# Another order of the calls on every engine, other PSUM banks, and 20 filler products in place of 51

## The edit

No instruction's form is changed, apart from the engine that has it: the lists of calls of all four compute engines are in another order, some of the calls that either can take move between VectorE and GpSimd, the table of banks is another one, and there are 20 fillers in place of 51. On VectorE three more `gain`, three more `shift`, three more `third_part` and one more `final`, and one `first_rest`, three `style` and one `block_keys` less; GpSimd has the other side of each. Fillers ahead of the end of tile 0's scans are 14 in place of 31; those from tile 1 to the last scan are 1 in place of 20; and 5 stand in the last part, where none stood. The lists are cut here to the start, the end and GpSimd's whole.

```diff
@@ banks @@
-    'dt': (2,),
-    'fold': (4,),
-    'dsum': (2,),
-    'in': (0, 1, 5, 0, 3, 2, 3, 0),
-    'xcT': (6, 3, 1, 0, 1, 1, 2, 0),
...
+    'dt': (3,),
+    'fold': (0,),
+    'dsum': (0,),
+    'in': (6, 2, 2, 6, 2, 1, 1, 1),
+    'xcT': (5, 3, 1, 0, 1, 1, 2, 0),
...
@@ tensor @@
-            project_in(0); project_in(1); fold_dt(); convolve(0); fold_norm(); project_in(2); transpose_xc(0)
-            project_bc(0); convolve(1); sum_squares(); transpose_xc(1); project_bc(1); turn_bc(0)
-            project_gate(0); keep_busy(0, 10); weights(0, 0); weights(0, 1); keep_busy(0, 1); spread(0, 0)
-            keep_busy(0, 6); spread(0, 1); keep_busy(0, 6); spread(0, 2); turn_bc(1); convolve(2); spread(0, 3)
-            project_in(3); spread(0, 4); transpose_xc(2); project_bc(2); weights(1, 0); weights(1, 1)
-            spread(0, 5); keep_busy(0, 8); spread(0, 6); project_gate(1); spread(0, 7); read_out(0, 0)
-            read_out(0, 1); spread(1, 0); read_out(0, 2); read_out(0, 3); spread(1, 1); turn_bc(2)
-            transpose_y(0); spread(1, 2); convolve(3); spread(1, 3); project_in(4); spread(1, 4)
-            transpose_xc(3); project_bc(3); weights(2, 0); weights(2, 1); spread(1, 5); keep_busy(1, 1)
-            project_out(0); spread(1, 6); project_gate(2); spread(1, 7); read_out(1, 0); read_out(1, 1)
...
-            spread(7, 7); read_out(7, 0); scores(3); read_out(7, 1); read_out(7, 2); transpose_o(2)
-            read_out(7, 3); transpose_v(3); project_wu(2); transpose_y(7); transpose_p(3, 0); transpose_z(6)
-            transpose_p(3, 1); project_out(7); project_qk(6); transpose_xm(7); weigh_v(3); project_v(6)
-            transpose_o(3); transpose_z(7); project_wu(3); project_qk(7); project_v(7); scores(4)
-            transpose_v(4); scores(5); transpose_v(5); transpose_p(4, 0); transpose_p(4, 1); transpose_p(5, 0)
-            weigh_v(4); scores(6); transpose_p(5, 1); transpose_o(4); transpose_v(6); weigh_v(5); scores(7)
-            transpose_p(6, 0); transpose_v(7); transpose_o(5); transpose_p(6, 1); project_wu(4)
-            transpose_p(7, 0); weigh_v(6); transpose_p(7, 1); project_wu(5); transpose_o(6); weigh_v(7)
-            project_wu(6); transpose_o(7); project_wu(7)
+            project_in(0); project_in(1); fold_dt(); convolve(0); project_in(2); fold_norm(); transpose_xc(0)
+            project_bc(0); convolve(1); sum_squares(); keep_busy(0, 1); transpose_xc(1); keep_busy(0, 1)
+            turn_bc(0); project_in(3); project_bc(1); project_gate(0); weights(0, 0); keep_busy(0, 2)
+            weights(0, 1); spread(0, 0); keep_busy(0, 1); spread(0, 1); keep_busy(0, 1); turn_bc(1)
+            keep_busy(0, 3); spread(0, 2); convolve(2); spread(0, 3); spread(0, 4); keep_busy(0, 2)
+            transpose_xc(2); keep_busy(0, 2); weights(1, 0); weights(1, 1); spread(0, 5); keep_busy(0, 1)
+            project_bc(2); spread(0, 6); project_gate(1); spread(0, 7); read_out(0, 0); read_out(0, 1)
+            spread(1, 0); read_out(0, 2); read_out(0, 3); spread(1, 1); turn_bc(2); transpose_y(0); spread(1, 2)
+            convolve(3); spread(1, 3); project_in(4); spread(1, 4); transpose_xc(3); project_bc(3)
+            weights(2, 0); spread(1, 5); project_out(0); weights(2, 1); spread(1, 6); project_gate(2)
...
+            project_wu(1); transpose_o(2); transpose_v(3); spread(7, 7); read_out(7, 0); read_out(7, 1)
+            read_out(7, 2); read_out(7, 3); scores(3); transpose_y(7); project_wu(2); transpose_z(6)
+            project_out(7); transpose_p(3, 0); project_qk(6); transpose_xm(7); transpose_p(3, 1); project_v(6)
+            weigh_v(3); transpose_z(7); keep_busy(8, 1); project_qk(7); project_v(7); transpose_o(3)
+            keep_busy(8, 2); scores(4); keep_busy(8, 2); transpose_v(4); transpose_v(5); scores(5)
+            transpose_p(4, 0); project_wu(3); transpose_p(4, 1); transpose_p(5, 0); transpose_v(6); weigh_v(4)
+            scores(6); transpose_o(4); transpose_p(5, 1); scores(7); weigh_v(5); transpose_v(7)
+            transpose_p(6, 0); transpose_p(6, 1); project_wu(4); transpose_o(5); transpose_p(7, 0); weigh_v(6)
+            transpose_p(7, 1); project_wu(5); transpose_o(6); weigh_v(7); project_wu(6); transpose_o(7)
+            project_wu(7)
@@ scalar @@
-            diagonals(0); diagonals(1); diagonals(2); diagonals(3); squares_of_condition(); take_dt(); silu(0)
-            take_folds(); squares_of_weights(); normalise(0); silu(1); square_sum(0); first_part(0)
-            second_part(0); take_sums(); take_bc3(0); decay(0); bounds(0); normalise(1); silu_gate(0)
-            take_weights(0, 0); take_weights(0, 1); square_sum(1); first_part(1); second_part(1); take_bc3(1)
...
+            diagonals(0); diagonals(1); diagonals(2); diagonals(3); take_dt(); squares_of_condition(); silu(0)
+            squares_of_weights(); take_folds(); normalise(0); silu(1); first_part(0); square_sum(0)
+            second_part(0); take_bc3(0); decay(0); normalise(1); take_sums(); first_part(1); square_sum(1)
+            take_weights(0, 0); bounds(0); silu_gate(0); take_weights(0, 1); take_bc3(1); decay(1)
+            second_part(1); bounds(1); silu(2); normalise(2); first_part(2); take_weights(1, 0); square_sum(2)
...
@@ gpsimd @@
-            memory(); constants(); root_front(0); gain(pool, 0); norm(0); widen_bc(0); third_part(pool, 0)
-            root_front(1); spread_c(0); split_b(0); gain(pool, 1); lay_b(0); shift(pool, 1); norm(1)
-            first_rest(pool, 1); widen_bc(1); split_b(1); lay_b(1); spread_c(1); root_front(2); gain(pool, 2)
-            shift(pool, 2); norm(2); widen_bc(2); third_part(pool, 2); skip(pool, 2); split_b(2); lay_b(2)
-            spread_c(2); root_front(3); gain(pool, 3); shift(pool, 3); norm(3); first_rest(pool, 3); widen_bc(3)
-            skip(pool, 3); root_style(0); split_b(3); lay_b(3); spread_c(3); root_front(4); gain(pool, 4)
-            style(pool, 1); shift(pool, 4); norm(4); first_rest(pool, 4); widen_bc(4); third_part(pool, 4)
-            split_b(4); skip(pool, 4); lay_b(4); root_style(1); spread_c(4); root_front(5); gain(pool, 5)
-            style(pool, 2); shift(pool, 5); first_rest(pool, 5); norm(5); third_part(pool, 5); widen_bc(5)
-            root_style(2); skip(pool, 5); split_b(5); lay_b(5); spread_c(5); root_front(6); gain(pool, 6)
-            norm(6); third_part(pool, 6); widen_bc(6); skip(pool, 6); root_style(3); split_b(6); lay_b(6)
-            spread_c(6); style(pool, 4); root_front(7); root_style(4); gain(pool, 7); block_keys(pool, 0)
-            shift(pool, 7); block_keys(pool, 1); norm(7); block_keys(pool, 2); widen_bc(7); third_part(pool, 7)
-            skip(pool, 7); split_b(7); spread_c(7); lay_b(7); block_keys(pool, 3); root_style(5); root_style(6)
-            join(pool, 0); join(pool, 1); final(pool, 1); join(pool, 2); final(pool, 2); root_style(7)
-            block_keys(pool, 6); block_keys(pool, 7); final(pool, 4); final(pool, 5); join(pool, 6)
+            memory(); constants(); root_front(0); norm(0); widen_bc(0); root_front(1); split_b(0); lay_b(0)
+            norm(1); widen_bc(1); first_rest(pool, 1); spread_c(0); split_b(1); lay_b(1); root_front(2)
+            gain(pool, 2); shift(pool, 2); spread_c(1); first_rest(pool, 2); norm(2); widen_bc(2); spread_c(2)
+            skip(pool, 2); third_part(pool, 2); split_b(2); lay_b(2); root_front(3); gain(pool, 3)
+            shift(pool, 3); style(pool, 0); norm(3); widen_bc(3); first_rest(pool, 3); root_style(0); split_b(3)
+            lay_b(3); third_part(pool, 3); skip(pool, 3); spread_c(3); root_front(4); norm(4)
+            first_rest(pool, 4); widen_bc(4); root_style(1); split_b(4); lay_b(4); root_front(5); spread_c(4)
+            skip(pool, 4); style(pool, 2); gain(pool, 5); norm(5); root_style(2); widen_bc(5); skip(pool, 5)
+            split_b(5); lay_b(5); spread_c(5); root_front(6); style(pool, 3); gain(pool, 6); norm(6)
+            widen_bc(6); first_rest(pool, 6); skip(pool, 6); root_style(3); split_b(6); lay_b(6); style(pool, 4)
+            root_front(7); root_style(4); gain(pool, 7); block_keys(pool, 0); shift(pool, 7); norm(7)
+            spread_c(6); widen_bc(7); block_keys(pool, 1); split_b(7); third_part(pool, 7); spread_c(7)
+            lay_b(7); block_keys(pool, 2); style(pool, 5); skip(pool, 7); block_keys(pool, 3); root_style(5)
+            style(pool, 6); join(pool, 0); final(pool, 0); root_style(6); root_style(7); block_keys(pool, 5)
+            block_keys(pool, 6); join(pool, 3); block_keys(pool, 7); join(pool, 4); join(pool, 5)
+            final(pool, 5); final(pool, 6)
@@ vector @@
-            add_style(2); stats_front(0); bias_front(0); base_bc(0); take_bc(0); shift(dve, 0); skip(dve, 0)
-            first_rest(dve, 0); scale_b(0); stats_front(1); demodulate(); decays(0); bias_front(1); base_bc(1)
-            take_bc(1); skip(dve, 1); scan(0, 0); scale_b(1); scan(0, 1); scan(0, 2); third_part(dve, 1)
...
```

(129 more changed lines are left out.)

46 lines of the change are left out of this document (removed), and 26 rows, old and new, of the table BANKS.

## What the kernel has to compute

```python
# first layer (x: sequences x 64 x 256, t_emb: one row for each sequence)
xr, gate = split(x @ W_in.T); xr = xr + t_emb
xc = silu(causal_conv4(xr) + b_conv)
xn = layernorm(xc) * ln_g + ln_b
Bm, Cm, dt = split(xn @ W_xproj.T)
dt = tanh(dt @ W_dt.T + b_dt) * 0.01
Ad = 1 + dt * -tanh(A_log);  Bd = Bm * min(norm(xn), 1)
for t in range(64):
    h = clip(h * Ad[t][:, :, None] + Bd[t][:, :, None] * xn[t][:, None, :], -10, 10)
    y[t] = einsum('bd,bdh->bh', Cm[t], h)
x = x + ((y + D * xn) * silu(gate)) @ W_out.T
# second layer (s1, s2: halves of the style)
z = layernorm(x * s1)
q, k, v = z @ Wq.T * dq, z @ Wk.T * dk, z @ Wv.T * dv * s2      # dq...: one factor per output and sequence
o = softmax(q @ k.T / 4) @ v                                    # 16 heads of 16
x = x + (o @ Ww.T * dw + v @ Wu.T * du)
```

## Baseline

| | |
|---|---|
| time, median of 3 | 281.39 us (280.8 to 282.74) |
| profiled execution: its time, and the span of its slowest core | 280.06 us, 277.8 us |
| spans of the eight cores | 271.1 to 277.8 us |
| mean granted TensorE clock of the cores | 0.969 to 0.984 |
| TensorE products busy | 257.1 us (93%), 2275 products |
| VectorE busy | 200.8 us (72%) |
| ScalarE, GpSimd busy | 111.6 us (40%), 106.7 us (38%) |
| the recurrence on VectorE (L1149) | 126 records, 807 ns each, 101.7 us |
| filler products (L644) | 51, 14.1 us |
| DMA | 15.85 MB, mean 57 GB/s |

### Profiler output for the unedited kernel

The page is one execution under the profiler, slowest core; times in us unless marked ns, Lnnn a source line. Parts: engine busy times, 40 slices in busy tenths (PEclk is TensorE's granted clock), DMA queues, the critical chain, the costliest instruction groups (busy, mean ns, idle before and its releaser), DMA issues. The chain is left out here.

```text
span 277.8 us, 6465 instructions; the slowest of 8 cores (271.1 to 277.8 us)
## 1 busy us (share of the span) xinstructions
PE 257.1 (93%) x2275; PEld 193.0 (69%) x2275; DVE 200.8 (72%) x373; ACT 111.6 (40%) x263; POOL 106.7 (38%) x159
## 2 busy tenths in 40 slices
PE   0899996899999999999999999999999899959992
PEld 0899982774883885786687587387558649836892
DVE  5214354699899896796889878799888983494743
ACT  1745564233324234144223334363861124254820
POOL 4002338436644655717442644777000122050021
PEclk9999669999999999999999999999999999995999
DMA  5695270351612601601610270017000010000011
GB/s 109 164 291 151 59 110 20 87 73 38 112 23 58 107 9 47 117 12 28 116 32 2 65 107 1 21 39 115 3 0 2 1 41 21 0 19 2 2 30 47
DMA packets 18575, 15.85 MB, mean 57 GB/s; under 512 B 5984, under 2 KB 17376, under 8 KB 18416
## 3 DMA queue, kind: packets, MB, share of 16 engines
q1 hardware_dynamic: 18544, 15.44, 26.6%
HBM read 11.24 MB, written 4.19 MB: 56 GB/s over the span
## 5 line engine op out<-in xcount | busy, mean ns | idle before, releaser
L1149 DVE CUSTOM_DVE_ANT_0 g<-ps_u,g,hi 128x512 f32<-128x512 f32 x126 | 101.7, 807 | 21.7 <-PE ps_u L500 15.8
L511 PE MATMUL ps_y<-g,cms 128*32 128x512 f32 x256 | 31.2, 599 | 0.0
L451 PE MATMUL ps<-xr,diag 128*128 128x128 f32 x256 | 30.7, 278 | 0.0
L451 PEld LDWEIGHTS ps<-xr,diag 128*128 128x128 f32 x256 | 29.2, 192 | 1.2 <-issue 1.1
L500 PE MATMUL ps_u<-xs,Wb 64*128 64x512 bf16 x128 | 25.7, 386 | 0.9 <-DVE g L1149 0.7
L439 PE MATMUL ps<-x_all,WinT 128*128 128x128 f32 x112 | 16.1, 306 | 7.8 <-DMA WinT<-WinT_dram 7.8
L439 PEld LDWEIGHTS ps<-x_all,WinT 128*128 128x128 f32 x112 | 15.1, 218 | 8.6 <-issue 8.6
L913 POOL TENSOR_TENSOR rsA<-veA,half_pow 128x1 f32<-128x1 f32 x8 | 4.4, 549 | 42.0 <-DVE veA L1077 42.0
L521 PEld LDWEIGHTS ps<-x_all,WinT 128*128 128x128 f32 x128 | 16.3, 207 | 2.2 <-issue 2.2
L521 PE MATMUL ps<-x_all,WinT 128*128 128x128 f32 x128 | 17.8, 297 | 0.0
L500 PEld LDWEIGHTS ps_u<-xs,Wb 64*128 64x128 bf16 x128 | 6.5, 92 | 15.0 <-issue 9.3
(11 more groups left out here) (193 smaller groups left out, 505.0 us busy)
## 6 DMA issues: line engine op xcount, KB each, us to landing
xn_parts<-parts SPq DMA_DIRECT2D x24, 128.0 KB, 2.3
xs<-xn_parts SPq DMA_DIRECT2D x16, 192.0 KB
xs<-xn_parts SPq DMA_DIRECT2D x16, 128.0 KB
L1T<-L1T_dram SPq DMA_DIRECT2D x1, 1280.0 KB, 12.8
WinT<-WinT_dram SPq DMA_DIRECT2D x2, 512.0 KB, 9.8
xs<-xn_parts SPq DMA_DIRECT2D x16, 64.0 KB
out_dram<-room SPq DMA_DIRECT2D x8, 128.0 KB, 2.2
WoutT<-WoutT_dram SPq DMA_DIRECT2D x1, 512.0 KB, 14.7
```

The lines of the kernel that those rows point to most:

```text
L451: mm = pe.matmul(ps[:, m * P:(m + 1) * P], diag[:, m, k, :], xr[:, m, t0 + k:t0 + k + T, :].rearrange("p t s -> p (t s)"), start=(k == 0), ...
L511: mm = pe.matmul(ps_y[32 * w:32 * w + 32, :], cms[:, n % 2, w, 32 * u:32 * u + 32], g[:, 4 * w + u, :], start=(u == 0), stop=(u == 3))
L1149: dve._custom_dve(bass.dve_ops.TENSOR_ADD_SAT, out=g[:, t % RING, :], in0=ps_u[step % UB][:, :], in1=before, s0=hi[:, at], s1=lo[:, at]).t ...
```

## On the chip

The kernel now needs 5.0% less time.

The changed kernel takes 268.31 us (median of 4, 265.68 to 268.48) beside 281.69 us for the one before in the same comparison: 0.9502 of it, 95% interval 0.9434 to 0.957. That is 13.4 us faster; the forecast was 5 us.

A forecast was written before the change was run, and what follows sets the result against it. TensorE's list was taken to set the pace from 50 to 240 us, chains through several engines before and after. Start -3, middle -2 and +1.5, end -1.5 sum to -5 us: 281.4 to 276.4 us, 8 in 10 between 268 and 285.

The forecast's parts named there:

- Start: Up to and between the first scans: first weights 1 us earlier, fewer fillers and tile 3's projection gone 2 us; together -3 us.
- Middle: 19 fillers fewer, 4.4 us, half in waits: -2 us; five more VectorE calls net, 3.4 us, idle time taking half: +1.5 us.
- Busy nearly without a gap: Between 50 and 240 us: TensorE busy 27.0 of 27 us from 102 to 129, so its list sets the pace.
- End: 250 to 264 us, clock 0.76: five fillers just ahead may hold it up, cost 1.2 us, give back 2.7; -1.5 us.
- The counter-scenario: Fewer fillers keep the low clock of 28 to 42 us some 12 us longer: 287.5 us; slower by over 1%: 0.21.

## Review

### Why the prediction was wrong

The forecast was 276.4 us (268 to 285) and the kernel took 268.3 us; the direction was right, and the size was not: 5 us were forecast and 13.4 came.

**The main cause of the measured time is the order of the calls (with the banks that go with it) on a TensorE that sets the pace: it waits less for the other engines, mostly so from tile 5 on.** Before's order with the filler counts of after, 19 fillers in place of 51, took 281.5 us beside 280.9, so the fewer fillers brought nothing. After's order from the scans of tile 7 on, put behind before's, took 275.3 us, and from the scans of tile 5 on 272.8 us. In before, tiles 1 to 7 took 157.5 us with TensorE busy 156.2. With the fillers taken out of that order they took 156.9 with 152.1 busy, so it has 4.8 us of waits; in after these stages take 152.1 us with 150.8 busy, 1.3 us of waits. From the last scan to the end TensorE idled 6.5 us before, at full clock, and 3.3 us after (4.3 without the five late fillers).

**Start, -3 us forecast: right in size.** It was to come from the turn of B and C and the gain of tile 1 being off the path, fewer fillers between the first scans and the projection of tile 3 gone from among them. The first scan came 0.5 us earlier by the median, and 1.8 us earlier (36.6 in place of 38.4) when counted from the core's first product, whose weights come at another time in each execution; tile 0's scans got 2.4 us shorter by the median, though three cores of after lost clock in them and took 19.6 to 21.1 us. With the start alone taken over the median was 18.35 us too. It is the order that gives this, not the fillers: with fewer fillers in before's order these scans took 22.0 us in place of 20.7.

**Middle, -2 us for 19 fillers fewer, +1.5 us for more work of VectorE: both missed.** The step assumed that a filler on a busy TensorE costs its 0.23 us at least half of the times. Taken out of before's order they gave 0.5 us in 157: they stood in waits. "Busy nearly without a gap" was read from a window in tiles 2 to 4, and there it holds: without fillers TensorE is busy 86.6 us of the 87.9 of tiles 1 to 4. But 16 of before's 20 fillers stood in tiles 5 to 7, where zeros counted as work: without them it is busy 65.5 us of 69.1. VectorE's added calls did make the 3.4 us of work that the step gives them, yet its busy time is 200.9 us beside 200.8, as another group of its instructions took 3.1 us less (the last section has them), and its scans wait 11.0 us for the spreads in place of 16.4: no loss of 1.5 us shows. What moved the middle was not in the sum: tiles 1 to 6 got 2.2 us shorter and tile 7 3.2 us, by calls that stand elsewhere.

**End, -1.5 us: the step that failed most, and with the wrong mechanism.** The forecast had the five late fillers hold the clock. Without them the kernel took 268.2 us, the end 44.4 us, at a clock of 1.00; and with five late fillers in before's order all eight cores lost clock there. The stretch after the last scan got 4.5 us shorter, and it did so wherever after's order stood from tile 7 on. One part is shown by itself: TensorE does real work of pair 3 where it waited for the softmax of pair 4. Moving only that projection of pair 3 in before took 2.1 us off (278.8 us) and left every core at full clock. Which calls give the rest is open. The clock was right as a symptom: it cost four of eight cores 1.5 to 2.6 us, but here real work held it up, and the five fillers added nothing.

**The counter-scenario, a low clock in the first scans: real, and in after too, on some cores.** Few fillers in before's order gave 0.87 in tile 0's scans, with all eight cores below 1, and made them 1.3 us longer. In after the projection of tile 3 and the order around it stand where the fillers stood, and the clock is 1.00 on five cores and 0.84, 0.84 and 0.91 on three; none of these three was the slowest. (The terms given for this scenario add up to 287.3 us, not to 287.5.) The page "TensorE: Matmul & The Clock Gate" of the Trainium skill says under "What's actually happening" that the throttled state is the default one and that activity releases it. The traces agree in this: the drops at 250.7 to 253.2 us, behind the waits for pair 4, went away when real products filled two of them.

What stays open: the table of banks was not tried by itself, nor was after's order with before's 51 fillers. By its traces only 1.3 us of waits are left there from tile 1 to tile 7, so the 4.1 us of fillers would no longer fit into waits; taking them out is likely a part of what the order gives, though worth nothing alone. And of the gain in tiles 1 to 4 and the part of tiles 5 to 7 that hangs on it (some 2.5 us) it isn't shown which calls make it.

### What to carry to other kernels

A filler's time isn't there to be won where it stands in a wait: take the fillers out of the sum, compare real work with the length of each stage, and the difference is roughly what a better order can give (here 157.5 - 152.1 us from tile 1 to tile 7, where 5.4 came, and 6.5 us after the last scan, where 3.8 came at full clock). Look first at the end, where few independent calls are left: keep one, like the last projection of the pair before, for the wait that the softmax opens. When two orders are joined, or calls moved, look at the seam: a bank that its earlier product still holds can give all of the gain back.
